# Two edge phases of a graph network: loops on every engine, or straight code with constant waits

**Trace summary.** One profiled execution on the slowest core, in us unless ns is written; L12 is line 12 of the kernel. 1 busy time (PEld: TensorE's weight loads), 2 busy tenths in 40 slices (PEclk: granted clock), 3 DMA queues, 4 the chain that ended last, 5 costly groups with the idle time before them and its releaser, 6 DMA issues. The chain is left out here.

```text
span 3651.7 us, 73093 instructions
## 1 busy us (share of the span) xinstructions
PE 2818.9 (77%) x20270; PEld 1869.5 (51%) x20270; DVE 1436.9 (39%) x4326; ACT 1246.6 (34%) x6520; POOL 1667.5 (46%) x1749
## 2 busy tenths in 40 slices
PE   8877777777777877777698878888878888788884
PEld 6644455454454555545475545544545455445442
DVE  4433333333333433334353443443444334434444
ACT  4332333323333333233242333333333333333332
POOL 3354544444444554445333444444554444444441
PEclk9977867777787777777756787777887777777876
DMA  5322222222222222222251222222222222222225
GB/s 161 93 70 59 70 64 68 64 64 63 66 68 65 76 69 68 65 62 71 74 177 56 64 61 62 61 61 61 65 63 62 61 62 61 61 61 61 63 62 155
DMA packets 226728, 264.39 MB, mean 72 GB/s; under 512 B 69464, under 2 KB 186944, under 8 KB 226566
## 3 DMA queue, kind: packets, MB, share of 16 engines
q0 software_dynamic: 85280, 156.13, 15.7%
q1 hardware_dynamic: 134854, 103.78, 9.9%
q10 hardware_dynamic: 6560, 4.10, 0.4%
HBM read 215.71 MB, written 48.09 MB: 72 GB/s over the span
## 5 line engine op out<-in xcount | busy, mean ns | idle before, releaser
L946 POOL DMA_INDIRECT G<-table,idx x1662 | 1594.4, 959 | 1720.9 <-DVE idx L1200 1218.8
L821 PE MATMUL aps<-Pr,S 128*32 128x160 f32 (+1 forms) x13296 | 1084.7, 405 | 272.8 <-issue 267.8
L821 PEld LDWEIGHTS aps<-Pr,S 128*32 128x32 f32 x13296 | 550.1, 128 | 690.5 <-issue 605.8
L1092 ACT ACTIVATE agg_sb<-aps 128x64 f32<-128x64 f32 x554 | 123.7, 223 | 1758.0 <-remote 1043.4
L810 DVE TENSOR_TENSOR Pr<-wps,G 128x384 f32<-128x384 f32 x554 | 307.2, 555 | 987.9 <-PE wps L799 412.5
L1188 DVE TENSOR_TENSOR S<-eq,meta_sb 128x384 f32<-128x384 f32 x554 | 307.9, 556 | 879.2 <-remote 727.1
L808 DVE TENSOR_TENSOR Pr<-wps,G 128x288 f32<-128x288 f32 x1385 | 549.9, 446 | 0.0
L1007 PE MATMUL tps<-ident,agg_sb 128*96 128x128 f32 (+1 forms) x554 | 197.7, 357 | 407.1 <-issue 272.7
L801 PE MATMUL wps<-tp_sb,query 64*128 64x224 f32 x1662 | 468.5, 424 | 2.8 <-issue 2.8
L799 PE MATMUL wps<-fc_sb,hid 100*128 100x192 f32 x1662 | 433.8, 410 | 10.4 <-issue 10.4
L1007 PEld LDWEIGHTS tps<-ident,agg_sb 128*96 128x96 f32 (+1 forms) x554 | 79.7, 144 | 624.6 <-issue 567.4
(11 more groups left out here) (121 smaller groups left out, 1719.2 us busy)
## 6 DMA issues: line engine op xcount, KB each, us to landing
query<-query_t SPq DMA_DIRECT2D x139, 192.0 KB
G<-table,idx POOLq DMA_INDIRECT x1662
rad<-split_d SPq DMA_DIRECT2D x417, 54.0 KB
acc<-zero POOLq DMA_DIRECT2D x40, 400.0 KB, 3.6
acc<-sums SPq DMA_DIRECT2D x554, 20.0 KB
table<-rows SPq DMA_DIRECT2D x20, 400.0 KB, 2.8
accin<-acc SPq DMA_DIRECT2D x20, 400.0 KB, 4.0
accout<-acc SPq DMA_DIRECT2D x20, 400.0 KB, 5.6
```

Of the source, the lines that this page charges most:

```text
L821: return nc.tensor.matmul(out_ap, s_ap, p_ap[:, cols], start=start, stop=stop, tile_position=tile)
L946: pool.indirect_dma_start(out=G[:, j, c, :], out_offset=None, in_=table[n][:, :], in_offset=bass.IndirectOffsetOnAxis(ap=idx[:, j, c:c + 1 ...
```

**Starting point.**

| | before |
|---|---|
| time, median of 3 without the profiler | 2458.65 us (2452.19 to 2459.64) |
| span of the profiled execution | 3651.7 us |
| TensorE matmul busy | 2818.9 us (77%), 20270 instructions |
| TensorE weight load busy | 1869.5 us (51%) |
| VectorE busy | 1436.9 us (39%) |
| ScalarE busy | 1246.6 us (34%) |
| GpSimd busy | 1667.5 us (46%) |
| mean granted TensorE clock | 0.775 |
| all instructions in the trace | 73093 |

**Computes.**

```python
h = jax.nn.silu(edge_features @ W_fc1 / np.sqrt(NEF))
w = h @ W_fc2 / np.sqrt(RN)              # weights of each edge, from a small net
e0 = h0[edge_src]; e1 = h1[edge_src]     # gathered rows of source nodes
y0 = edge_attr[:, :1]; y1 = edge_attr[:, 1:]
m0a = w0 * e0 * y0
m0b = w3 * jnp.einsum('eui,ei->eu', e1, y1) / np.sqrt(3.0)
m1a = (w1 * e0)[:, :, None] * y1[:, None, :]
m1b = w2[:, :, None] * (e1 * y0[:, :, None])
ns = jax.ops.segment_sum(mid_s, edge_dst, num_segments=N) * inv
nv = jax.ops.segment_sum(mid_v, edge_dst, num_segments=N) * inv
```

**Change tried.** Each engine's `rolled` loop over quads, and SyncE's own loop, becomes a Python loop, so that all 70 quads of each phase are written out with integers i. The order of the work on each engine, the tiles and the semaphores stay. The other branch (`chunk`), for inputs that don't fit windows, keeps its loop.

```diff
+def unrolled(count, body):
+
+    for i in range(count):
+        body(i)
...
-                        quad(0)
-                        quad(1)
-                        with sp.Fori(2, NQUAD - 3) as i:
-                            quad(i)
-                        quad(NQUAD - 3)
-                        quad(NQUAD - 2)
-                        quad(NQUAD - 1)
+                        unrolled(NQUAD, quad)
                         drain()
...
                     with pool.If(is_windowed(pool)):
-                        rolled(pool, NQUAD, quad)
+                        unrolled(NQUAD, quad)
...
                         radial_weights(0, 0)
-                        rolled(pe, NQUAD, quad, tail=2)
+                        unrolled(NQUAD, quad)
...
-                        rolled(act, NQUAD, quad, tail=2)
+                        unrolled(NQUAD, quad)
...
                         scale(0, 0)
-                        rolled(dve, NQUAD, quad, tail=2)
+                        unrolled(NQUAD, quad)
```

**After the run.** New time over old: 1.0081, so slower.

Straight code with constant waits takes 2475.3 us (median of 4 runs, 2473.3 to 2477.7) against 2458.2 us (median of 4 runs, 2452.2 to 2459.6) before. The ratio of the runs is 1.0081 with a 95% interval of 1.0069 to 1.0094 (the two medians alone give 1.007): a small loss, 17 us, where a gain of some 160 us had been forecast.

A forecast was written before the change was run, and what follows sets the result against it. It took the edge phases as paced by TensorE or GpSimd with register work on the path: 554 x 0.3 = 166 us off 2459 gives 2293. It predicted 2295 us, with 2140 to 2430 us 8 times in 10.

The forecast's parts named there:

- a gain of some 160 us: Both edge phases: register work and loop branches removed, 554 x 0.3 = 166 us, from 2459 to 2293 us; faster 0.8.
- whether TensorE or GpSimd sets that pace, its register work lies on the path: Edge phases: whichever of the two engines sets about 3.75 us a superchunk, removing its register work shortens the run, 166 us.
- 0.3 us for each of 554 superchunks: Edge phases: register work taken as 0.2 to 0.5 us a superchunk without the profiler, 0.3 us used, 166 us in sum.
- 1.33 us of idle on GpSimd between superchunks: GpSimd's gathers in the profile: 0.30 us idle within a superchunk, 1.33 us between, so register work about 1.0 us a superchunk.
- 541 us of "issue" idle on TensorE: TensorE before aggregation and transposes: 268 and 273 us waiting for nothing shown, about 1.0 us a superchunk, likeliest threshold register arithmetic.
- the profiler stretches small steps: Edge phases: the profile's 1.0 us of register work a superchunk should be 0.2 to 0.5 us without the profiler.
- the pace that the prediction had estimated from 2080 us and 554 superchunks: Edge phases without the profiler: some 2080 us of 2459 us, so about 3.75 us a superchunk.
- the way to the slower side: TensorE's code: some 160 blocks stall it 1.5 us each while gathers fill queues, 240 us less 166, about 2535 us; slower 0.13.
- the other phases take some 380 us: Outside the edge phases: an estimate that leaves 380 us of the 2459 us for the rest.
- the 4 to 5 MB of code: Instruction streaming: straight code must stream some 4 to 5 MB, against 0.38 MB looped, small beside 264 MB of data.

**Why the prediction was wrong.**

**The main cause.** The time of this kernel is that of one stream of gathers on GpSimd: 1662 indirect DMAs, three for each superchunk of 384 edges, usually 1.25 us from start to start, 2103 of the 2476 us, with no gap above 0.314 us within a phase. With a third of them left out the looped kernel took 2288.3 us in place of 2458.2 us. Register work in the loops of all engines was hidden beneath it, so writing it out gained nothing. The straight code then cost 17 us because the same gathers took 1599 us in place of some 1574 us: TensorE's code, streamed in 16 KB packets, makes some gathers land late, VectorE falls out of step with the gathers, and its operations on SBUF alone, which build the selection matrix (select, and above all scale), hold a gather back where they meet its start. With TensorE alone back in a loop the kernel took 2457.0 us, and with the two VectorE operations cut to four columns 2453.6 us, against 2475.3 us.

**The step that failed: "whether TensorE or GpSimd sets that pace, its register work lies on the path".** This is the step that carried the whole gain, 0.3 us for each of 554 superchunks or 166 us. GpSimd does set the pace; its register work is not on the path. With GpSimd looped and all else straight, the gap from one superchunk's gathers to the next is 0.30 us, the same as between gathers of one superchunk, and the same as in straight code. The 0.30 us are there whichever form the code has, and registers are worked out within them or within the 0.95 us; which, no run tells. (That kernel took 2483.3 us, its profiled execution 2475.3 us; the difference is open, but nothing of a gain lay in the loop.)

**Why it looked otherwise.** The prediction read 1.33 us of idle on GpSimd between superchunks, and 541 us of "issue" idle on TensorE, from a profiled execution of 3652 us, while the kernel takes 2458 us. It scaled these down by guess, on the premise that the profiler stretches small steps. With GpSimd alone straight and the four others looped the profile was unstretched at 2453.6 us: GpSimd was idle for 561 us before its gathers against the 1721 us of the stretched profile, in gaps of 0.30 us, and TensorE's "issue" idle time at the two places was 75 + 89 = 164 us, hidden beneath the gathers. What stretched that one profile is open. Neither the profiler nor loops alone do, since the fully looped kernel with two gathers per superchunk was profiled at 2284.7 us and timed at 2288.3 us. What was sound in that profile were the usual duration and spacing of the gathers: 0.947 us and 1.25 us from start to start, both medians. TensorE's durations were not: a matmul of the aggregation took 405 ns there and 333 ns in the unstretched profile, at mean granted clocks of 0.775 and 0.955. Three times 1.25 is 3.75 us, exactly the pace that the prediction had estimated from 2080 us and 554 superchunks. The two were not put side by side: if a superchunk takes as long as its three gathers one after another, there is no room for a gain on any other engine.

**Where register work counts.** With a third of the gathers left out, straight code took 2261.3 us and looped code 2288.3 us: 27.0 us, 0.05 us a superchunk, when TensorE is busy 95% and more. TensorE's idle time before the transposes of the aggregates fell by 28.6 us between the two, from 89.3 to 60.7 us of "issue", which is where the time most likely went. The 0.3 us assumed was six times too large even where it is on the path; under the full stream of gathers it is nothing.

**Code streaming.** The prediction named it as the way to the slower side, with 240 us of stalls on TensorE. Streaming was the source of the loss, but by another route, and the loss was 17 us. A stall of TensorE on its own code was not seen: within its groups of aggregation and edge-weight matmuls no start comes more than 0.54 us after the one before, in some 15,500 steps of the straight kernel and with 165 packets on the way. In one case followed through that trace TensorE's idle time of 2.40 us ends as VectorE's products do (1743.74 + 1.18 = 1744.92 us, and its weights load from 1744.99 us). The packets get in the way of data instead: in that case the last of the gather's completions landed at 1743.19 us, 2 us after the one before it, with a 16 KB packet of 0.94 us in between. It is no single case: in the 70 superchunks where such a packet starts within 1 us after the issue of the last gather, and the superchunk before was in time, the last completion comes 2.81 us after that issue at the median, against 1.66 us in the 255 others. The Trainium skill ("Runtime: NRT & Kernel Launch", Instruction fetch mechanics) says that the cost of crossing a 16 KB boundary is "mostly hidden"; for the engine that runs the code this case agrees, with no step over 0.54 us; for the gathers that share the core's DMA engines it does not. Why the last completion is 2 us late when the packet lasts 0.94 us stays open, as does whether the two were on one DMA engine.

**The collision.** A gather usually takes 0.946 us. It took up to 1.35 us when one of VectorE's two operations with two SBUF inputs was under way as it began: select (which makes `eq`) or, in 104 of the 126 long gathers, scale (which makes `S`). Those 104 ended 0.82 us after scale did (0.815 to 0.821 us from the 10th to the 90th percentile). The products, with one input from PSUM, did not do this (a start anywhere from 0.5 us before the gather to its beginning leaves 0.945 to 0.946 us). The Trainium skill ("SBUF — State Buffer", two separate sides) says that VectorE and GpSimd share a port pair that a VectorE operation with two SBUF inputs locks against a GpSimd operation that reads SBUF; the trace agrees, with 89 to 94% of the long gathers (over 1.0 us) overlapping these two operations. The order decides: where scale begins 0.1 us after the gather or later, the gather takes 0.945 us and scale its usual 0.55 us, and of 26 gathers with which scale began together (within 0.035 us) 24 took no longer than 0.949 us; the other two, 1.35 and 1.40 us, are not explained. With GpSimd alone straight VectorE starts its products 1.72 us after the issue of each superchunk's last gather, and so select and scale mostly fall between the sensitive moments: only 7 gathers are over 1.1 us, 74 in the straight form.

**What was right.** The pace of 3.75 us, and that the other phases take some 380 us (148.4 + 166.4 + 58.5 = 373 us, from the starts of the first and last gathers), and the 4 to 5 MB of code (3.99 MB). That the loss came by code packets, which it had named, is in part luck: the stall that it priced did not occur.

**What to carry to other kernels.**

Where one engine issues work back to back at a fixed interval, multiply that interval by its count before costing anything on other engines: if it gives the time of the phase, only that interval or that count can make the kernel faster. Check that the profiled span agrees with the time without the profiler; if it doesn't, idle times in it are not evidence, nor are durations on TensorE if its mean granted clock is lower too; here the medians of the gathers' duration and spacing held. Straight code is not free for its neighbours: here TensorE's code packets went with late gathers. So leave an engine with much code in its loop while it has time to spare (2457.0 us with TensorE looped, 2475.3 us with it straight), and try straight code where that engine sets the pace (27 us less with a third of the gathers left out). Where GpSimd's gathers run back to back, look at what VectorE starts on SBUF operands just before each of them.

**What the runs showed that was not expected.**

- Loops or straight code on GpSimd make no difference to a stream of indirect DMAs: 0.95 us and a gap of 0.30 us in both.
- Timing is self-locked: with little disturbance (GpSimd alone straight) VectorE starts its products at 1.72 us (1.65 to 1.87 us at the 5th and 95th percentiles) after the gather's issue, and collisions nearly vanish (1.7 us in all, as 1662 x 1 ns by the means of 947 and 946 ns), against about 27 us when that lock is broken (1662 x 16 ns, 962 less 946).
- A gather that meets a running scale ends 0.82 us after scale does, whether scale began 0.4 or 0.1 us before it; 24 of 26 gathers with which scale began together took their usual time.
- Shortly before 17 of the 23 falls of the granted clock in the straight kernel TensorE's matmuls had paused for 1.5 to 2.7 us; 113 us at half clock cost no time while the gathers bind.
- 27 us, 1.2% of 2288 us, is all that loops with register thresholds cost this kernel when TensorE sets the pace, and TensorE's idle time before one group of matmuls falls by as much. The straight form gained them although 537 of its 1116 gathers took over 1.0 us, 16 in the looped one: the stretching did not keep the straight form from being faster there.
